# One matmul group for B and C in a fused state-space and expert kernel

**Profile.** One profiled execution on the slowest core, in us unless ns is written; L12 is line 12 of the kernel. 1 busy time (PEld: TensorE's weight loads), 2 busy tenths in 40 slices (PEclk: granted clock), 3 DMA queues, 4 the chain that ended last, 5 costly groups with the idle time before them and its releaser, 6 DMA issues.

```text
span 1461.8 us, 34395 instructions
## 1 busy us (share of the span) xinstructions
PE 1321.7 (90%) x11551; PEld 1109.1 (76%) x11551; DVE 1004.7 (69%) x2322; ACT 875.4 (60%) x1610; POOL 749.2 (51%) x848
## 2 busy tenths in 40 slices
PE   5976899898999898999969899999979999999996
PEld 5974677677777676777747677777759999999995
DVE  3765989899999999999825777644425555555553
ACT  2313578788887777887645444545535565655653
POOL 5002577777777777777720355100025565565653
PEclk9997999999999999999969999999989999999998
DMA  8975223333333331222131222233322233223231
GB/s 204 248 193 148 71 65 96 101 103 119 101 96 119 119 105 57 78 81 73 66 116 62 89 84 87 82 100 102 93 81 78 80 88 90 80 83 92 85 89 23
DMA packets 110134, 143.52 MB, mean 98 GB/s; under 512 B 11555, under 2 KB 89230, under 8 KB 109879
## 3 DMA queue, kind: packets, MB, share of 16 engines
q1 hardware_dynamic: 96936, 109.60, 24.8%
q0 software_dynamic: 12992, 32.28, 8.1%
q10 hardware_dynamic: 80, 0.00, 0.0%
HBM read 95.11 MB, written 48.45 MB: 98 GB/s over the span
## 4 chain that ended last, share of the span: by engine, by line
PE 55%; DVE 20%; issue 8%; DMA 7%; ACT 5%; POOL 3%; SPq 1%; DVEq 0%; POOLq 0%; ACTq 0%
PE ps L1847 12%; PE ps L1798 7%; PE ps L1647 5%; PE ps L1867 4%; PE ps L1869 4%; PE ps L1868 4%; DVE arena L1237 3%; PE ps L1669 3%; DMA arena<-in_L_ffn_W_dram 3%; PE ps L1679 2%; PE ps L1811 2%; DMA w_all<-in_x_dram 2%; PE ps L1813 2%; PE ps L1812 2%; DVE arena L1161 2%
## 5 line engine op out<-in xcount | busy, mean ns | idle before, releaser
L1537 DVE SCALAR_TENSOR_TENSOR arena<-arena,g_scale 128x512 f16<-128x512 f32 x159 | 119.3, 750 | 135.6 <-ACT arena L1021 135.6
L839 POOL DMA_INDIRECT arena<-ffn_rows,arena x106 | 109.5, 1033 | 187.6 <-issue 187.3
L1018 ACT ACTIVATE arena<-ps,inv_h 128x512 f32<-128x512 f32 x159 | 107.3, 675 | 155.6 <-PE ps L1847 155.6
L1847 PE MATMUL ps<-arena,w_all 128*128 128x256 f16 x1590 | 186.3, 275 | 1.9 <-DVE arena L1547 1.9
L1497 DVE SCALAR_TENSOR_TENSOR arena<-arena,g_scale 128x768 f16<-128x768 f32 (+1 forms) x90 | 92.8, 1039 | 128.8 <-ACT arena L1008 128.8
L1847 PEld LDWEIGHTS ps<-arena,w_all 128*128 x1590 | 154.9, 98 | 22.8 <-issue 2.3
L847 POOL DMA_INDIRECT out_dram<-arena x106 | 107.6, 1015 | 125.2 <-DVE arena L1553 106.9
L1005 ACT ACTIVATE arena<-ps,inv_h 128x768 f32<-128x768 f32 (+1 forms) x90 | 79.9, 888 | 148.6 <-PE ps L1798 148.6
L1798 PE MATMUL ps<-arena,w_all 128*128 128x384 f16 (+1 forms) x900 | 157.5, 328 | 11.1 <-DMA arena<-n_cols 11.1
L1867 PE MATMUL ps<-w_all,arena 128*128 x636 | 156.5, 246 | 1.0 <-DVE arena L1553 1.0
L1869 PE MATMUL ps<-w_all,arena 128*128 x636 | 156.5, 246 | 0.0
(11 more groups left out here) (287 smaller groups left out, 3428.1 us busy)
## 6 DMA issues: line engine op xcount, KB each, us to landing
ffn_rows<-arena SPq DMA_DIRECT2D x30, 576.0 KB, 3.6
arena<-in_txt_dram SPq DMA_DIRECT2D x128, 96.0 KB
arena<-in_L_ffn_W_dram SPq DMA_DIRECT2D x18, 576.0 KB, 6.0
w_all<-in_x_dram SPq DMA_DIRECT2D x16, 588.0 KB
n_cols<-arena SPq DMA_DIRECT2D x30, 288.0 KB, 3.2
arena<-n_cols SPq DMA_DIRECT2D x30, 288.0 KB, 3.1
ffn_rows<-arena SPq DMA_DIRECT2D x29, 289.5 KB, 2.7
arena<-ffn_rows SPq DMA_DIRECT2D x29, 288.0 KB, 2.9
```

Of the source, the lines that this page charges most:

```text
L1537: dve.scalar_tensor_tensor(g_lo[t.par][:, cs, :], g32[i].rearrange("p (c t) -> p c t", c=2), g_scale[:, 0:1], g_hi[t.par][:, cs, :], ALU.m ...
L1847: last = nc.tensor.matmul(o, W[0:n, bass.ds(e, 1), c * P:(c + 1) * P], r, start=m == 0, stop=m == 4)
```

**Starting point.**

- time, median of 3 runs: 1464.79 us (1464.52 to 1469.24)
- the profiled execution's own time: 1463.54 us
- its span: 1461.8 us
- TensorE matmul busy: 1321.7 us (90%)
- VectorE busy: 1004.7 us (69%)
- ScalarE busy: 875.4 us (60%)
- GpSimd busy: 749.2 us (51%)
- mean granted TensorE clock: 0.961 of full speed

**Reference program.**

```python
def step(h, x_t):
    zxbcdt = x_t @ W_in
    z = zxbcdt[:, :D_INNER]
    xBC = zxbcdt[:, D_INNER:D_INNER + CONV_CH]
    dt = zxbcdt[:, D_INNER + CONV_CH:]
    xBC = silu(xBC * w_last + conv_b)
    x = xBC[:, :D_INNER].reshape(B, NHEADS, HEADDIM)
    Bm = xBC[:, D_INNER:D_INNER + D_STATE]
    Cm = xBC[:, D_INNER + D_STATE:]
    dt = softplus(dt + dt_bias)
    dA = exp(dt * A)
    h = h * dA[:, :, None, None] + (dt[:, :, None] * x)[..., None] * Bm[:, None, None, :]
    y = einsum('bhpn,bn->bhp', h, Cm) + D[None, :, None] * x
    y = y.reshape(B, D_INNER) * silu(z)
    y = y * rsqrt(mean(y * y, -1, keepdims=True) + EPS) * norm_w
    return (h, (y @ W_out, h))
```

**Modification.** B and C of a group come from one accumulation group of five matmuls with 128 output rows (B in partitions 0 to 63, C in 64 to 127), in one PSUM bank. One tanh over 128 partitions and 384 columns takes the place of one over 64 partitions and 768. Two VectorE products follow, one for C, which reads partitions 64 to 127 and writes partitions 0 to 63, and one for B in place. The buffer for B and C spans 128 partitions. The transposes of y of tile 1 go to bank 5 and those of tile 2 to bank 4, and the wait for the product of B and C moves from the former to the latter.

```diff
--- before.py
+++ after.py
@@ -229,8 +229,8 @@
         k3 = lambda ap, w: ap.rearrange("p (k w) -> p k w", w=w)
         zx = [ar.take(2 * GT * D_INNER).rearrange("p (k a c) -> p k a c", k=GT, a=2) for _ in range(2)]
         zs, xs = [[b[:, :, a] for b in zx] for a in range(2)]
-        BC = [ar.take(2 * GT * P, D_STATE).rearrange("p (a t) -> p a t", a=2) for _ in range(2)]
-        Bs, Cs = [[b[:, a] for b in BC] for a in range(2)]
+        BC = [ar.take(2 * GT * P).rearrange("p (a t) -> p a t", a=2) for _ in range(2)]
+        Bs, Cs = [[b[0:D_STATE, a] for b in BC] for a in range(2)]
         h_in = [k3(ar.take(GT * D), D) for _ in range(2)]
         xn32 = k3(ar.take(GT * D), D)
         xn_h = k3(ar.take(GT * D).bitcast(f16), PK)
@@ -450,7 +450,7 @@
         RT_COUNT, RT_SLOT = 16, 35
         SM_LINKS = 5
         WP_BANKS = ((0, 5), (5, 5), (10, 4))
-        T2_BANK = (6, 4, 5)
+        T2_BANK = (6, 5, 4)
         LG_BANK, LG_COL = 2, 400
         Y_BANK = (7, 6, 7)
         O_BANK, O_COL = (1, 1, 0), (0, D, 0)
@@ -902,7 +902,7 @@
                         act.activation(dtv[:, q * HEADS:(q + 1) * HEADS], ps[:, b + 1, 384:390], ACT.Identity, scale=inv_in[:, 0:1])
                         act.activation(zx[par][:, q], ps[:, b:b + 2, 0:384], ACT.Tanh, scale=inv_in[:, 0:1]).then_inc(th_done, 1)
                     else:
-                        act.activation(BC[par], ps[0:D_STATE, b:b + 2, 0:384], ACT.Tanh, scale=inv_in[0:D_STATE, 0:1]).then_inc(th_done, 1)
+                        act.activation(BC[par][:, 0], ps[:, b, 0:384], ACT.Tanh, scale=inv_in[:, 0:1]).then_inc(th_done, 1)
 
                 def square(k):
                     if not valid(prv):
@@ -1232,9 +1232,12 @@
                         return
                     at_least(dve, th_done, 4 * group.n + q + 1)
                     b = pair(q)
-                    n = P if q < 3 else D_STATE
-                    dst = zx[par][:, q] if q < 3 else BC[par]
-                    dve.scalar_tensor_tensor(dst, dst, 1.0, ps[0:n, b:b + 2, 0:384], ALU.add, ALU.mult).then_inc(silu_done, 1)
+                    if q < 3:
+                        dst = zx[par][:, q]
+                        dve.scalar_tensor_tensor(dst, dst, 1.0, ps[:, b:b + 2, 0:384], ALU.add, ALU.mult).then_inc(silu_done, 1)
+                    else:
+                        dve.scalar_tensor_tensor(Cs[par], BC[par][D_STATE:P, 0], 1.0, ps[D_STATE:P, b, 0:384], ALU.add, ALU.mult)
+                        dve.scalar_tensor_tensor(Bs[par], Bs[par], 1.0, ps[0:D_STATE, b, 0:384], ALU.add, ALU.mult).then_inc(silu_done, 1)
 
                 def y_first(k):
                     if not valid(prv):
@@ -1646,10 +1649,8 @@
                             for i, (c0, c1) in enumerate(((0, 384), (384, PROJ))):
                                 last = nc.tensor.matmul(ps[:, b + i, 0:c1 - c0], T[0:n, q], W[0:n, c0:c1], start=m == 0, stop=m == 4)
                         else:
-                            for i in range(2):
-                                c0 = PROJ + i * D_STATE
-                                last = nc.tensor.matmul(ps[0:D_STATE, b + i, 0:384], W[0:n, c0:c0 + D_STATE], T[0:n].rearrange("p k t -> p (k t)"),
-                                                        start=m == 0, stop=m == 4)
+                            last = nc.tensor.matmul(ps[:, b, 0:384], W[0:n, PROJ:IN_W], T[0:n].rearrange("p k t -> p (k t)"),
+                                                    start=m == 0, stop=m == 4)
                     last.then_inc(proj_mm, 1)
 
                 def y_tile(k):
@@ -1706,7 +1707,7 @@
                     at_least(pe, y2_done, 3 * prv.n + k + 1)
                     if k == 0:
                         at_least(pe, y1_done, 3 * prv.n + 2)
-                    if k == 1 and valid(group):
+                    if k == 2 and valid(group):
                         at_least(pe, silu_done, 4 * (group.n + 1))
                     for c in range(3):
                         last = nc.tensor.transpose(ps[:, T2_BANK[k], c * P:(c + 1) * P], y[:, k, c * P:(c + 1) * P], ident[:, :])
```

**After the run.** New time over old: 1.0138, so slower.

The changed kernel takes 1486.33 us (median of 4 runs, 1484.7 to 1488.74), against 1466.9 us before, in runs on the same chip. The ratio is 1.0138 with a 95% interval of 1.0121 to 1.0156: 1.4% slower, about 19 us.

What follows compares the result with a forecast made beforehand. In the state-space stage neither VectorE nor TensorE was taken to have much room, the chain of waits passing between them. 9 us gained from fewer matmuls less 3 us lost on VectorE gave 6 us faster, 1459 us, between 1452 and 1466.

Steps and rivals of the forecast that it cites:

- TensorE and VectorE share the pace of the stage: State-space stage, 250 to 500 us: VectorE busy 231.71 of 250 us, TensorE 227.28; the chain of waits passes between them.
- 13 of 30 groups: State-space stage: B and C's ten matmuls hold 22.4 us of the chain, about 13 groups at 1.74 us each.
- two in three to VectorE: State-space stage: VectorE sets the pace in about two groups in three, so its extra cost shows there.
- Five matmuls fewer gain up to 11.2 us, 9 of them kept: B and C matmuls, state-space stage: half their 22.4 us on the chain is 11.2 us; 9 us counted as gain.
- VectorE pays 0.16 us per group, some 3 us on the path: Product of B and C: 937 ns becomes two of 549 ns; 4.7 us over 30 groups, some 3 us lost.
- ScalarE moves forward with a shorter tanh: Tanh of B and C: 895 ns to about 0.5 us; ScalarE, which waited 21.1 us for these matmuls, can start earlier.
- The freed bank is worth nothing: Tile 1's transposes of y can start without B and C's product, but matmuls behind still wait; nothing counted.
- At worst VectorE is the bound everywhere and 4.7 us show, 1469.5 us: State-space stage: TensorE only waits longer and VectorE's extra 4.7 us all show; slower by over 0.3% given 0.08.

**Why the prediction was wrong.**

The prediction was 1459 us, 6 us faster than before, and the changed kernel was 1.4% slower, about 19 us. The main cause, outright: the change left TensorE with less to do in a stage where VectorE sets much of the pace, its granted clock fell from 0.96 to 0.92 of full speed between 250 and 500 us and from 1.00 to 0.93 between 600 and 715 us, and the slow stretches fell on matmuls that the rest of the group waits for. Giving TensorE five useless matmuls per group took 0.78% of the 1.38% back. Beside it, the new product that reads partitions 64 to 127 and writes 0 to 63 did not overlap with the instruction ahead of it on VectorE, nor the next product with it (1.26 us in place of 0.97 us from the instruction ahead of the products to the one behind). With that product read from partitions 0 to 63 the changed kernel was 0.67% slower than before in place of 1.38%.

- **TensorE and VectorE share the pace of the stage.** Right, as far as the busy times show it: VectorE was busy for 231.7 of 250 us, TensorE for 227.3. The shares counted from it do not fit together: 13 of 30 groups were given to the matmuls of B and C and two in three to VectorE, more than 30 in all, so some would have to count for both.
- **Five matmuls fewer gain up to 11.2 us, 9 of them kept.** This is the step that failed. It treated TensorE's speed as given. Taking five matmuls per group from the kernel before, with nothing else changed, made it slower: 1475.3 against 1467.5 us. The granted clock was 0.91 in place of 0.96 between 250 and 500 us. Putting five useless matmuls per group back into the changed kernel made it faster, 1477.5 in place of 1486.3 us (ratios to the kernel before 1.0060 and 1.0138). Ten projection matmuls take 1.64 us on the chain of waits at 2.4 GHz, and 3.23 us at 1.2 GHz. In all, the projection matmuls of z, x and dt had 98 us of the chain after the change and 67 us before. In one group TensorE had just waited 1.72 us for VectorE before the clock fell; in the next it waited 0.69 us at the same place and the clock stayed up. The Trainium skill, "TensorE: Matmul & The Clock Gate", section "A second HAM failure mode: psum-queue depth-cycling", tells of another kernel, whose short idle times between groups of matmuls made the clock switch between its two levels. The trace agrees in that group, with matmul pairs of 0.85 us behind the wait of 1.72 us in place of 0.49 us. That the wait brought the fall about was not tested by a run.
- **VectorE pays 0.16 us per group, some 3 us on the path.** The mechanism was right and the size was off. The mean durations came as forecast (556 and 546 ns against 937 ns). What counts is from start to start: 1.26 us against 0.97 us, 0.29 us per group. Two products that did not cross partitions cost 0.06 us per group, and 1467.9 us in all against 1467.5 us. With the crossing taken out the changed kernel took 1480.0 us in place of 1486.3 us, and with the useless matmuls in as well 1472.4 in place of 1477.5 us: 5 to 6 us by the medians, 6 to 10 us by the ratios to the kernel before that ran beside each. The 0.23 us that the crossing adds in each of 30 groups make 6.9 us. Whether part of the gain went through TensorE's clock, 0.94 in place of 0.92 between 250 and 500 us in the one execution that was profiled, is open. The Trainium skill, "VectorE: DVE Perf Modes", section "Two Vector instructions with no wait between them", gives a model in which an instruction waits until all earlier ones are finished when an input of it starts in another group of 32 partitions than the first input from the same memory did in the last instruction that read that memory. The trace agrees: the crossing product started 0.22 us after its forerunner in place of 0.10 us, and the product behind it 0.57 us later in place of 0.47 us, against two products that stay at partitions 0 to 63.
- **ScalarE moves forward with a shorter tanh.** It did: 573 ns in place of 895, and its wait for these matmuls fell from 21.1 to 0.9 us. No gain from it is seen: VectorE's wait for ScalarE's decay rose from 19.2 to 31.5 us, and ScalarE's wait for the decay matmuls ahead of that rose from 43.5 to 62.4 us. No run tests the shorter tanh alone.
- **The freed bank is worth nothing.** Right as far as it can be told: with banks and waits put back the changed kernel had a ratio of 1.0148 (1.0118 to 1.0178) to the kernel before, 1489.4 us, against 1.0138 (1.0121 to 1.0156), 1486.3 us, with them changed.
- **At worst VectorE is the bound everywhere and 4.7 us show, 1469.5 us.** This named the slower side and missed both sources. It let TensorE wait longer and priced that at nothing, where less work and longer waits went with a lower clock.

The account: the two parts put right together bring the changed kernel from 1486.3 to 1472.4 us, a ratio of 1.0018 (1.0000 to 1.0037) to the kernel before. What remains, about 3 us, is not settled: between 600 and 715 us the clock was 0.96 even so, in place of 1.00; two products in place of one cost 0.4 us by the medians, with an interval that holds zero. Put right one at a time the two parts brought 0.78% and 0.71%, and together 1.20%. The useless matmuls put back both TensorE's work and the time at which later matmuls begin. That the clock alone matters is argued from the kernel before with matmuls taken away: nothing was added to it or moved behind anything else, and what its trace shows beside that is slower matmuls. How much TensorE must do to keep its clock was not tried. Nor was a version with C at partitions 0 to 63 from the start.

**What to carry to other kernels.**

In a stage where TensorE is nearly full but waits in turn with another engine, work taken from it is no gain until the granted clock after is known; count a lower clock in the waiting groups as a way to end slower, and read which matmuls stand behind the wait. Cost a VectorE instruction from the start of the one ahead to the start of the one behind, not by its mean duration. A fold that puts two results on different partitions has to pay for bringing them together, here 0.23 us per group beyond the cost of a second instruction.

**What the runs showed of the hardware that was not expected.**

- Half as many matmuls for B and C in the kernel before, all else equal, made it 0.43% slower (0.26% to 0.60%), with a granted clock of 0.947 in place of 0.961 over the span.
- Five useless matmuls per group made the changed kernel faster: its ratio to the kernel before fell from 1.0138 to 1.0060.
- A VectorE product from partitions 64 to 127 to partitions 0 to 63 took 556 ns against 537 ns for one that stays at 0 to 63, but neither it nor the next one overlapped with what was ahead: 1.26 us against 1.03 us from the instruction ahead to the one behind.
